# A transformer block on one core: the tokens' chain cut in two halves, each with its own PSUM bank

## The edit

The chain of each group becomes two chains (halves 0 and 1, two tiles each), plus a common one for the gate, the ranks and the slots ("half 2"). Half 0 has PSUM bank 6, half 1 bank 7; buffer T is laid out in two halves, and most semaphores of the chain exist once for each half. A step that treated two tiles in two banks at once now treats one tile in one bank. Half 0 starts once the group's first two tiles are attended to. A half of the next group starts once the logits of that half of the group before are made. The host's model of time (`Clock`) is new: it adds the chain's own TensorE time to the main list and follows VectorE and ScalarE. ScalarE copies turned rows that are placed behind a score step ahead of that step's exponential. The diff, cut to its core:

```diff
--- before.py
+++ after.py
...
-DVE_LAG = 0.5
-DVE_SHARE = 0.9
-HOP = 1.0
+HOP = 0.8
 SCATTER_EVERY = 3.0
...
-        k["T"] = at("T", 32, [P, C, GN])
+        k["T"] = at("T", 32, [P, 2, C, GN // 2])
...
+HALF_STEPS = [
+    ("stats1", "dve", 1.7, 1.6), ("norm1a", "dve", 1.5, 0), ("norm1b", "dve", 1.5, 0), ("turn1a", "pe", 0.45, 0.7),
+    ("turn1b", "pe", 0.45, 0.7), ("cscore", "pe", 1.8, 0), ("cmax", "dve", 0.6, 0.8), ("cturn", "pe", 0.25, 0.5),
+    ("cprod0", "pe", 0.86, 0), ("c0", "dve", 1.0, 0), ("cprod1", "pe", 0.86, 0), ("c1", "dve", 0.85, 0),
+    ("stats2", "dve", 1.7, 1.6), ("norm2a", "dve", 1.5, 0), ("norm2b", "dve", 1.5, 0), ("turn2a", "pe", 0.45, 0.7),
+    ("turn2b", "pe", 0.45, 0.7), ("f0", "pe", 3.43, 0), ("g0", "dve", 1.5, 0), ("f1", "pe", 3.43, 0),
+    ("g1", "dve", 1.5, 0), ("stats3", "dve", 1.7, 1.6), ("norm3a", "dve", 1.5, 0), ("norm3b", "dve", 1.5, 0),
+    ("x1", "dve", 1.6, 0), ("stats4", "dve", 1.7, 1.6), ("xn", "dve", 0.8, 0), ("turn3a", "pe", 0.45, 0.7),
+    ("turn3b", "pe", 0.45, 0.7), ("logits", "pe", 1.8, 0)]
+GROUP_STEPS = [
+    ("lmax", "dve", 0.5, 1.2), ("groups", "dve", 2.5, 0), ("keep", "dve", 2.0, 0), ("choose", "dve", 2.5, 0),
+    ("hot", "dve", 2.5, 0), ("rank", "pe", 0.5, 0), ("place", "dve", 3.0, 0), ("reach", "dve", 1.5, 0),
+    ("slots", "dve", 2.5, 0)]
...
+class Clock:
...
+    def take(self, who, least, at, cost, behind):
+
+        p = max(self.p[who], least, self.running(at))
+        if who == "pe":
+            if self.end(p - 1) >= at and p - 1 >= max(self.p[who], least):
+                p -= 1
+            done = max(at, self.end(p)) + cost
+            self.shift += cost
+        else:
+            before = max(self.p[who], least, p - 1)
+            if p < len(self.order) and not (self.dve_time(*self.order[p]) and at + cost / 2 > self.end(p)):
+                p = before
+            self.dve_through(p)
+            done = self.dve = max(at, self.dve) + cost
+        self.p[who] = p
+        if behind:
+            self.act_through(p if who == "dve" else p - 1)
+            done = max(done + HOP / 2, self.act) + behind
+        return p, done
...
+    def ready(g, h):
+        steps, i, at, place = chains[g, h]
+        name = steps[i][0]
+        needs = []
+        if i == 0 and h < 2:
+            p = attended[g * GT + 2 * h + 1]
+            at, place = clock.end(p) + HOP + 1.0, max(place, p)
+            if g:
+                needs.append(("logits", g - 1, h))
+        if i == 0 and h == 2:
+            needs += [("logits", g, 0), ("logits", g, 1)]
+            if g:
+                needs.append(("slots", g - 1, 2))
+        if name == "turn1a" and g:
+            needs.append(("lmax", g - 1, 2))
+            if h == 1:
+                needs.append(("place", g - 1, 2))
+        if name == "hot" and g:
+            needs.append((f"scatter{SCATTER_STEPS - 1}", g - 1, 2))
+        if any(n not in done for n in needs):
+            return None
+        for n in needs:
+            at, place = max(at, done[n][1]), max(place, done[n][0])
+        return at, place
+
+    while chains:
+        able = [(found, key) for key in chains for found in [ready(*key)] if found]
+        (at, place), (g, h) = min(able, key=lambda f: (f[0][0], f[1]))
+        steps, i, *_ = chains[g, h]
+        name, who, cost, behind = steps[i]
+        crosses = i == 0 or steps[i - 1][1] != who or steps[i - 1][3]
+        p, end = clock.take(who, place, at + HOP * bool(crosses), cost, behind)
+        put(p, (name, g, h))
+        done[name, g, h] = p, end
+        chains[g, h] = [steps, i + 1, end, p]
+        if i + 1 == len(steps):
+            del chains[g, h]
+            if h == 2:
+                for n in range(SCATTER_STEPS):
+                    q = max(p, clock.running(end + n * SCATTER_EVERY))
+                    put(q, (f"scatter{n}", g, h))
+                    done[f"scatter{n}", g, h] = q, end + n * SCATTER_EVERY + 2.0
     return places
...
+            def token(name, g, h):
+                bank = ps[:, TK + h % 2, :]
                 if name[:4] == "turn":
-                    n, half = int(name[4]) - 1, "ab".index(name[5])
-                    if half:
-                        pe.wait_ge(s["T_copied"], 6 * g + 2 * n + 1)
+                    n, i = int(name[4]) - 1, "ab".index(name[5])
+                    if i:
+                        pe.wait_ge(s["T_copied"][h], 6 * g + 2 * n + 1)
                     elif n < 2:
-                        pe.wait_ge(s["h_ready"], 2 * g + n + 1)
+                        pe.wait_ge(s["h_ready"][h], 2 * g + n + 1)
                     else:
-                        pe.wait_ge(s["xn2_ready"], g + 1)
-                    if n == 0 and half == 0 and g:
+                        pe.wait_ge(s["xn2_ready"][h], g + 1)
+                    if n == 0 and i == 0 and g:
                         pe.wait_ge(s["lexped"], g)
-                        pe.wait_ge(s["ranks_read"], g)
+                        if h:
+                            pe.wait_ge(s["ranks_read"], g)
+                    for c in range(C):
+                        mm = pe.transpose(bank[:, c * P:(c + 1) * P], H[:, 2 * h + i, c * P:(c + 1) * P], ident[:])
+                    mm.then_inc(s["turned"][h], 1)
+                elif name == "cscore":
+                    pe.wait_ge(s["T_copied"][h], 6 * g + 2)
                     for i in range(2):
-                        c = 2 * half + i
-                        for t in range(GT):
-                            mm = pe.transpose(ps[:, TK + i, t * P:(t + 1) * P], H[:, t, c * P:(c + 1) * P], ident[:])
-                    mm.then_inc(s["turned"], 1)
-                elif name == "cscore":
-                    pe.wait_ge(s["T_copied"], 6 * g + 2)
-                    for t in range(GT):
                         for e in range(C):
-                            mm = pe.matmul(ps[:, TK, t * KC:(t + 1) * KC], T[:, e, t * P:(t + 1) * P],
+                            mm = pe.matmul(bank[:, i * KC:(i + 1) * KC], T[:, h, e, i * P:(i + 1) * P],
                                            Gc[:, e, g // G * KC:(g // G + 1) * KC], start=(e == 0), stop=(e == C - 1))
-                    mm.then_inc(s["cscored"], 1)
+                    mm.then_inc(s["cscored"][h], 1)
                 elif name == "cturn":
-                    pe.wait_ge(s["cexped"], g + 1)
-                    for t in range(GT):
-                        mm = pe.transpose(ps[:, TK + 1, t * P:(t + 1) * P], cprobs[:, t, :], ident[:])
-                    mm.then_inc(s["cturned"], 1)
+                    pe.wait_ge(s["cexped"][h], g + 1)
+                    for i in range(2):
+                        mm = pe.transpose(bank[:, i * P:(i + 1) * P], cprobs[h][:, i, :], ident[:])
+                    mm.then_inc(s["cturned"][h], 1)
                 elif name[:5] == "cprod":
-                    half = int(name[5])
-                    pe.wait_ge(s["cp_copied"], g + 1)
-                    if half:
-                        pe.wait_ge(s["c_copied"], 2 * g + 1)
-                    for i in range(2):
-                        mm = pe.matmul(ps[:, TK + i, :], cprobsT[:, 2 * half + i, :], Vc[:, g // G, :],
-                                       start=True, stop=True)
-                    mm.then_inc(s["c_made"], 1)
+                    i = int(name[5])
+                    pe.wait_ge(s["cp_copied"][h], g + 1)
+                    if i:
+                        pe.wait_ge(s["c_copied"][h], 2 * g + 1)
+                    pe.matmul(bank, cprobsT[h][:, i, :], Vc[:, g // G, :], start=True, stop=True
+                              ).then_inc(s["c_made"][h], 1)
                 elif name in ("f0", "f1"):
-                    half = int(name[1])
-                    pe.wait_ge(s["T_copied"], 6 * g + 4)
+                    i = int(name[1])
+                    pe.wait_ge(s["T_copied"][h], 6 * g + 4)
                     if g == 0:
                         pe.wait_ge(s["w_loaded"], 64)
-                    if half:
-                        pe.wait_ge(s["f_copied"], 2 * g + 1)
+                    if i:
+                        pe.wait_ge(s["f_copied"][h], 2 * g + 1)
+                    for e in range(C):
+                        mm = pe.matmul(bank, T[:, h, e, i * P:(i + 1) * P], W1_sb[:, e, :],
+                                       start=(e == 0), stop=(e == C - 1))
+                    mm.then_inc(s["f_made"][h], 1)
+                elif name == "logits":
+                    pe.wait_ge(s["T_copied"][h], 6 * g + 6)
                     for i in range(2):
-                        t = 2 * half + i
                         for e in range(C):
-                            mm = pe.matmul(ps[:, TK + i, :], T[:, e, t * P:(t + 1) * P], W1_sb[:, e, :],
-                                           start=(e == 0), stop=(e == C - 1))
-                    mm.then_inc(s["f_made"], 1)
-                elif name == "logits":
-                    pe.wait_ge(s["T_copied"], 6 * g + 6)
```

(165 more changed lines are left out.)

119 lines of the change are left out of this document (51 added, 68 removed), and 6 rows, old and new, of the table TOKEN_STEPS.

## The computation

```python
a = _attention(inputs, inputs, inputs, Wq, Wk, Wv, causal=True) + inputs
h = _layer_norm(a, gamma, beta)
c = _attention(h, context, context, Wcq, Wck, Wcv, causal=False) + h
h = _layer_norm(c, gamma, beta)
f = jax.nn.relu(jnp.einsum('bse,ed->bsd', h, W1) + b1)
out = jax.nn.relu(_layer_norm(f + h, gamma, beta))
x = x + out
...
w, idx = _gate(xf, wg)                  # softmax, best 4 of 8 groups, best 4 experts
pos = (jnp.cumsum(oh, axis=0) * oh).sum(-1) - 1
xe = xp[buf_tok].reshape(E, cap, DIM)   # gather by expert
h = jax.nn.silu(jnp.einsum('ecd,edh->ech', xe, w1)) * jnp.einsum('ecd,edh->ech', xe, w3)
out = jnp.einsum('ech,ehd->ecd', h, w2) * buf_w.reshape(E, cap, 1)
z = jax.nn.silu(xf @ sw1) * (xf @ sw3) @ sw2
```

## Where the time went without the edit

| | before |
|---|---|
| median of 3 runs | 2588.52 us (2586.75 to 2593.53) |
| profiled execution, its own time | 2592.08 us |
| span in the profile | 2590.4 us |
| TensorE busy (PE) | 2494.1 us, 96% |
| VectorE busy (DVE) | 1265.3 us, 49% |
| ScalarE busy (ACT) | 712.7 us, 28% |
| GpSimd busy (POOL) | 775.7 us, 30% |
| mean granted clock of TensorE | 0.984 of full speed |

### Its profile

One profiled execution on the slowest core, in us unless ns is written; L12 is line 12 of the kernel. 1 busy time (PEld: TensorE's weight loads), 2 busy tenths in 40 slices (PEclk: granted clock), 3 DMA queues, 4 the chain that ended last, 5 costly groups with the idle time before them and its releaser, 6 DMA issues. The chain is left out here.

```text
span 2590.4 us, 31542 instructions
## 1 busy us (share of the span) xinstructions
PE 2494.1 (96%) x11384; PEld 1860.7 (72%) x11384; DVE 1265.3 (49%) x2323; ACT 712.7 (28%) x1089; POOL 775.7 (30%) x766
## 2 busy tenths in 40 slices
PE   7999999999899998999997999999999999999997
PEld 5454545555454544778787789999999899999987
DVE  2134445354554454465553454455544555445454
ACT  0121111122111212222122334343433434334332
POOL 1200111203021111102013444455534555345343
PEclk9999999999999998999998999999999999999999
DMA  4101001020201011133244555555555555545553
GB/s 163 44 17 49 33 17 65 1 81 1 82 17 65 1 65 66 65 114 98 81 164 133 171 185 165 170 176 187 182 157 170 189 185 190 157 160 184 156 173 109
DMA packets 133933, 290.56 MB, mean 112 GB/s; under 512 B 25062, under 2 KB 25062, under 8 KB 131808
## 3 DMA queue, kind: packets, MB, share of 16 engines
q1 hardware_dynamic: 89536, 181.91, 21.3%
q0 software_dynamic: 44320, 107.64, 13.0%
HBM read 233.54 MB, written 77.10 MB: 120 GB/s over the span
## 5 line engine op out<-in xcount | busy, mean ns | idle before, releaser
L61 PE MATMUL ps_exp<-xeT_hi,ew_hi 128*128 x1472 | 496.2, 337 | 0.0
L63 PE MATMUL ps_exp<-xeT_hi,ew_lo 128*128 x1472 | 485.9, 330 | 0.0
L62 PE MATMUL ps_exp<-xeT_lo,ew_hi 128*128 x1472 | 485.3, 330 | 0.0
L1363 POOL DMA_INDIRECT out<-yo,slots x160 | 219.8, 1374 | 276.6 <-DVE yo L1514 241.3
L63 PEld LDWEIGHTS ps_exp<-xeT_hi,ew_lo 128*128 128x128 f32 x1472 | 277.1, 188 | 10.2
L62 PEld LDWEIGHTS ps_exp<-xeT_lo,ew_hi 128*128 128x128 f32 x1472 | 277.7, 189 | 9.1
L61 PEld LDWEIGHTS ps_exp<-xeT_hi,ew_hi 128*128 128x128 f32 x1472 | 277.6, 189 | 8.8
L267 POOL TENSOR_SCALAR veps<-mv 128x4 f32<-128x4 f32 x32 | 15.1, 471 | 863.4 <-DVE mv L280 863.4
L1497 DVE TENSOR_TENSOR gate_e<-ps_exp,sil_e 128x320 f32<-128x320 f32 (+3 forms) x184 | 99.3, 540 | 327.5 <-ACT sil_e L1463 327.5
L850 PE MATMUL ps_att<-V,probsT 128*128 128x512 f32 x544 | 254.1, 610 | 4.5 <-ACT probsT L941 4.1
L831 PE MATMUL ps_att<-xnT,QM 128*128 128x512 f32 (+3 forms) x640 | 244.4, 531 | 0.0
(11 more groups left out here) (192 smaller groups left out, 3639.8 us busy)
## 6 DMA issues: line engine op xcount, KB each, us to landing
w_raw<-in_L_ffn_w SPq DMA_DIRECT2D x98, 1024.0 KB, 5.2
XN<-in_x SPq DMA_DIRECT2D x8, 1024.0 KB, 5.4
T<-in_x SPq DMA_DIRECT2D x8, 1024.0 KB, 5.1
x<-A SPq DMA_DIRECT2D x8, 1024.0 KB, 4.2
xn<-H SPq DMA_DIRECT2D x8, 1024.0 KB, 4.3
xn2T<-T SPq DMA_DIRECT2D x8, 1024.0 KB, 4.6
xT<-xn2T SPq DMA_DIRECT2D x8, 1024.0 KB, 10.3
x1t<-x SPq DMA_DIRECT2D x8, 1024.0 KB, 6.2
```

What stands on the lines that cost most here:

```text
L61: pe.matmul(out, lhsT[0], rhs[0], start=start, stop=False)
L62: pe.matmul(out, lhsT[0], rhs[1], start=False, stop=False)
L63: return pe.matmul(out, lhsT[1], rhs[0], start=False, stop=stop)
L1363: pool.indirect_dma_start(out=out, out_offset=bass.IndirectOffsetOnAxis(ap=slots[:, e, t, 0:1], axis=0), in_=yo[:, t, :], in_offset=None, ...
```

## On the chip

Faster: a run takes 1.7% less time than it did.

The changed kernel takes 2546.45 us (median of 4 runs, 2544.61 to 2549.16) against 2589.74 us before (4 runs, 2586.75 to 2593.53). The ratio is 0.983, with a 95% interval from 0.982 to 0.985: 43 us, or 1.7%, faster.

The account below looks back on a forecast made before the run. TensorE, 96% busy, was taken to bound the kernel. 2588.5 - 12 (waits for turning rows) - 6 (their clock) - 10 (border idle) - 5 (border clock) + 6 (new waits) = 2561.5 us; predicted 2561, range 2541 to 2582.

Parts of the forecast that it names:

- two places: Where the chain touches TensorE's idle time and nearby clock loss: waits for rows to turn, and the border to the experts.
- The border to the experts: Last group's slots come over 14 us earlier; 10 us of TensorE's 13.9 us idle and 5 us of clock come back.
- TensorE's waits for the rows of H: Behind a norm's second half and the last normalisation, 8.8 and 8.6 us; 12 of these 17.4 us were to go.
- The clock behind those waits: Speed lost near the long waits for turning rows: 6 us back, an estimate, with 5.2 us lost in one stretch.
- The price of the finer chain: The chain's TensorE places about double, 216 against 112, costing 6 us of new waits.
- the turned input rows: TensorE's 12.1 us of waits behind them hang on ScalarE's copies, which the change leaves alone; they stay.
- The way to the other side: Tighter plan wrong more often: 0.3 us new waiting at each of 216 places, 65 us, giving 2620 us; slower had chance 0.10.

## Review

### Why the prediction was right, and where its terms were off

The forecast was 2561 us (2541 to 2582), 27 us less than before, by adding up what two places would give. The time was 2546.45 us, 43 us less, inside the range and near its lower end. The border to the experts gave about what was forecast. The block of attention and shared expert gave 32.2 us where the terms sum to 12, and the reason that the forecast gave for that block is not the one that the runs bear out; that the time still lay in the range is in part the width of the range. (The times of stretches are those of the profiled executions, whose spans differ by 47.5 us.)

**The main cause.** The gain comes from dividing the chain, under a placement that knows that the parts share VectorE. With the new kind of model and equal margins the undivided chain took 2591.25 us, as much as the kernel before, and the divided one 2547.86 us. The halves alone are not enough: placed by the old rule they took 2595.24 us, and 2554.77 us once that rule counted VectorE as one engine. The gain is 32.2 us in the block of attention and shared expert and 13.5 us at the border to the experts. Which part of the division does it (smaller steps, a bank for each half, the earlier start of the first half) no run takes apart.

**TensorE's waits for the rows of H.** H is the buffer of normalised rows, which TensorE turns. The forecast was that 12 of 17.4 us would go, because the other half fills the gap while one half is with VectorE. All of them went. But they also fell to 2.0 us with a better placement and no halves, so these waits are not what tells the divided chain from the undivided one. What the undivided kernel kept was 24.3 us of waits for ScalarE's turned probabilities (11.4 in the changed kernel), and a late last chain. Its trace shows why: in the four longest of these waits, 14.8 us together, VectorE turned to the attention's scores 2.4 to 3.6 us after they were complete, because it was at the chain's steps (in one of the four partly at steps of the gate, which the change does not divide). A normalising step of four tiles takes 2.7 us there, one of two tiles 1.4 us in the changed kernel. That the shorter steps are the reason for the shorter waits is likely, but no run shows it alone. The waits for the shared expert's split operand (5.3 us before, in two waits) went as well; the forecast had not counted them.

**The clock behind those waits.** The forecast took 6 us; it was 13.4 us in that block (24.2 to 10.8 us of speed not granted). This is the term that was mis-sized most. I had counted one stretch at 0.87 and guessed the rest. A wait of 5.5 us in the changed kernel is followed by 8 matmuls in 6.57 us that take 3.60 us elsewhere, so this wait costs half as much again as its row says. The Trainium skill, "TensorE: Matmul & The Clock Gate", says in its section "What's actually happening" that the throttled state is the default, and that activity releases it. The trace agrees: the 20 us with this wait have a granted clock of 0.83, and the 20 us before and after them 1.00. How much clock a given sum of waits costs is not settled. With halves and tight margins the waits sum to 33.2 us, the longest is 3.7 us, and 7.2 us of speed are not granted; with ScalarE's order undone the sum is 31.1 us, the longest 4.2 us, and 12.6 us are not granted.

**The border to the experts.** The forecast was 10 us of idle time and 5 of the clock, since the slots would come over 14 us earlier. They came 71.5 us earlier, and the idle time fell by 11.5 us. The transposes and the first 18 products behind it took 4.9 us less, 2.2 us of them inside the experts' own stretch. With the last scatters held back to where they began before, the border took 24.0 us again and the kernel 2562.41 us, 16 us more. The size was right, and beyond the first 14 us the earlier slots bring nothing: TensorE is then still busy with the shared expert. Of the two reasons given, the overlap of the halves and the start of a group's chain before the slots of the group ahead of it are made, the second is not enough: the undivided chain, placed by the new model, had it too, and its slots came only 2.2 us earlier than before.

**The price of the finer chain.** The forecast was 6 us of new waiting for twice as many TensorE places. There are 7.5 us: one wait of 5.5 us for the dense layer's copy, and 2.0 us more behind the turned input rows, which I had expected to stay. The 5.5 us are a chance meeting: VectorE's next instruction in order was a split of the shared expert's input, held up by ScalarE and a load, and the copy stood behind it. So the size was right by luck.

**The way to the other side.** The forecast named a plan that is wrong at every place, with 2620 us. That danger was real, and milder: the halves placed by the old rule took 2595.24 us, with 33.6 us of waits for H.

**ScalarE's order.** The change moves 8 copies of 112 ahead of an exponential. Undone, the kernel took 2545.97 us: nothing. The forecast gave it no term, rightly.

### What to carry to other kernels

A serial chain that runs beside a bound engine can cost it time in two ways: its steps are not ready in the static order (or hold up others on an engine that they share), and its end releases the next stage late. Look at both, since here the undivided chain with the better placement finished its block 12.3 us sooner and took 11.1 us longer over the border. Splitting the chain helped both, once the host's placement counted VectorE once across all chains, which alone was worth 40 us. The Trainium skill, "Perfetto Trace Analysis", section "Matmuls", says that independent matmul groups should rotate through different PSUM banks so that copies out of one overlap the next group's matmuls. No run here changes the banks alone; what the runs show is that halves with a bank each took 2595.24 us, no better than before, while the order of the steps was wrong.

### What the runs showed that was not expected

- Granted clock. A single wait of 5.52 us was followed by 8 matmuls in 6.57 us instead of 3.60, and the 13.4 us of clock in the second block were 42% of that block's gain of 32.2 us.
- Chains that are longer each and end sooner. Before, the last group's chain began at 1177.6 us, right behind the slots of the group before it (1177.5), and took 165 us to its first scatter (1342.9). In the changed kernel its first half began at 1028.4 us, its second at 1059.5, and its slots' first scatter came at 1271.4, after 243 and 212 us. It gains by its start, not by its length. But an early start is not enough: the undivided chain under the new placement began at 1119.0 us and took 222 us, to 1340.7. These rows are of VectorE's timeline of the kernel before:

```profile
1177.50 0.17 DVE L1232 CAST slot<-r_slot 128x16 int32<-128x16 f32 x1
1177.58 2.46 DVE L276 BATCH_NORM_STATS2 stats<-A 128x6 f32<-128x512 f32 x4
```

and these of the changed kernel:

```profile
1028.44 1.28 DVE L275 BATCH_NORM_STATS2 stats<-A 128x6 f32<-128x512 f32 x2
1059.51 1.28 DVE L275 BATCH_NORM_STATS2 stats<-A 128x6 f32<-128x512 f32 x2
```

- A wait that is put down to ScalarE and begins at VectorE. In the undivided chain under the new model the waits for the turned probabilities double (12.2 to 24.3 us). ScalarE is not the cause of the four longest: it had stood idle for 7.8 to 16.7 us until VectorE had the maximum of the scores. The ten shorter ones, 9.5 us together, are left open.
